# A decoder layer's self-attention with three score banks, five heads of scores ahead, and its projection one batch ahead

### What is the reference?

```python
x = x + self_attention(layernorm(x))          # 16 heads of 16, per-head layer norm of q and k, rotary angles
x = x + cross_attention(layernorm(x), ctx)    # 77 keys; softmax, then relu(out @ W1 + b1) @ W2 + b2
x = x + moe(layernorm(x))                     # 8 experts, top 2, silu(x @ w1) * (x @ w3) @ w2, hidden 512

# self_attention, for one batch
qkv = h @ w_qkv.T
q, k = layer_norm_per_head(q), layer_norm_per_head(k)
q, k = rope(q), rope(k)
out = softmax(q @ k.T / 4) @ v @ w_proj.T + b_proj
```

### What was edited?

The scores for the maxima use three banks (0, 1, 6) in turn; the attention's output projection goes to bank 5, and the turned maxima to bank 7. Five heads of scores are taken a round earlier, so that a round does slots 5 to 15 of the next batch and 0 to 4 of the one after it, in an order written out per engine. `dve_split_max` no longer negates; the sign is put on by ACT's copy to mT. SP sends the maxima rows before the residual store. In the projection PE works a batch ahead of the normalisation, ACT's widening and affine steps are those of the batch before, and the row normalisation `norm_rows` goes from DVE to ACT. The same diff renames the opening rounds of the cross-attention accordingly, without other work. Left out below: semaphore and buffer declarations, the functions `pe_round`, `act_round` and `dve_round` that are removed, the ACT round of the self-attention, the lead-in of the projection and the calls in the first cross rounds.

```diff
+SCORE_BANKS = (0, 1, 6) * 5 + (1,)
+REUSED = [next(k for k in range(1, H) if SCORE_BANKS[(slot - k) % H] == SCORE_BANKS[slot]) for slot in range(H)]
...
                 pe.wait_ge(A["stack"][r.side][slot // HALF], r.turns(LOADS, LOADS))
-            wait(pe, A["max"], r.count(H, slot - 1))
+            wait(pe, A["max"], r.count(H, slot - REUSED[slot] + 1))
             for qt in range(TT):
-                last = nc.tensor.matmul(bank[slot % 2][:, qt * keys:(qt + 1) * keys],
+                last = nc.tensor.matmul(bank[SCORE_BANKS[slot]][:, qt * keys:(qt + 1) * keys],
                                         qst[r.side][0:ROWS, h, qt * P:(qt + 1) * P],
...
-            nc.vector.tensor_scalar(mrest[:], maxes[:, :, :].rearrange("p h t -> p t h"), -1.0, None, ALU.mult)
-            for a in range(TERMS):
-                dve.drain()
-                last = nc.vector.tensor_copy(mterms[:, :, a, :], mrest[:])
-                if a < TERMS - 1:
-                    dve.drain()
-                    nc.vector.tensor_tensor(mrest[:], mrest[:], mterms[:, :, a, :], ALU.subtract)
-            last.then_inc(A["mterms"], 1)
+            whole = maxes[:, :, :].rearrange("p h t -> p t h")
+            nc.vector.tensor_copy(mterms[:, :, 0, :], whole)
+            dve.drain()
+            nc.vector.tensor_tensor(mrest[:], whole, mterms[:, :, 0, :], ALU.subtract)
+            dve.drain()
+            nc.vector.tensor_copy(mterms[:, :, 1, :], mrest[:])
+            dve.drain()
+            nc.vector.tensor_tensor(mterms[:, :, 2, :], mrest[:], mterms[:, :, 1, :], ALU.subtract
+                                    ).then_inc(A["mterms"], 1)
...
         def rows_bank(A):
-            return bank16[0 if A is C else 6]
+            return bank16[0 if A is C else 7]
 
         def pe_max_rows(pe, A, r):
             pe.wait_ge(A["mterms"], r.count(1, 1))
             if A is not C and not r.opening:
-                pe.wait_ge(a_x1, r.count(1, -1))
+                wait(pe, a_q2t, r.count(1, -2))
             for qt in range(TT):
...
                 act.wait_ge(A["aug"][1 - r.side], r.previous().turns(16 * TERMS, 16 * TERMS))
-            nc.scalar.copy(mT[:], rows_bank(A)[0:TERMS * H, 0:S]).then_inc(A["mT"], 1)
...
             pe.wait_ge(A["exp"], r.count(H // per, (g + 1) * GROUP // per))
             if half == 0:
                 wait(pe, A["attn"], r.count(2, chunk - 1))
+            if half == 0 and chunk == 1:
+                if A is not C:
+                    wait(pe, a_x1, r.count(1))
+                elif r.first:
+                    pe.wait_ge(a_x1, NB)
             for kt in range(tiles):
...
                     load(Round(1), 0)
...
             def self_round(r):
-                if r.at(1):
-                    load(r.at(1), 1)
...
+                elif not r.first:
+                    load(r.at(1), 1)
                 residual(r)
                 if r.pair is not None:
                     load_expert(r.count(1, -2))
+                if r.first:
+                    for i in range(2):
+                        sp.wait_ge(p_store[i], STORES * NB // 2)
+                    sp.wait_ge(p_vsb, NB)
                 if r.at(2):
                     load(r.at(2), 0)
                 elif r.last:
                     sp.wait_ge(A["st"], H * (NB - 1) + HALF)
                     load_cross(Round(1), 0)
+                if r.at(-2):
+                    store_queries(r.at(-2))
+                sp_max_rows(sp, *((A, r.at(1)) if r.at(1) else (C, Round(0))))
                 if r.at(-1):
                     store_residual(r.at(-1))
-                sp_max_rows(sp, *((A, r.at(1)) if r.at(1) else (C, Round(0))))
...
+                    pool.wait_ge(A["max"], r.at(1).count(H, 12))
...
                 nc.scalar.copy(qkT[r.side][:, :, 1, :, :], direct).then_inc(p_second, 1)
+
+            def norm_rows(r):
+                act.wait_ge(p_xTps, r.count(1, -1))
+                rows = x_all[:, bass.ds(r.count(TT), TT), :]
+                for tt in range(TT):
+                    tile = bass.ds(r.count(TT, tt), 1)
+                    last = nc.scalar.activation(xn[r.side][:, tt, :], rows[:, tt, :], ACT.Identity,
+                                                scale=row_rstd[:, tile], bias=row_shift[:, tile])
+                last.then_inc(p_xn, 1)
...
                                ).then_inc(s_v2, 1)
 
             def project(r):
-                if r.at(0):
+                here, before = r.at(0), r.at(-1)
+                if r.first:
                     deviations(r)
-                if r.at(0) and r.at(1):
+                    row_roots(1)
+                    act.wait_ge(p_shift, 1)
+                if before:
+                    widen(before)
+                if here and r.at(2):
+                    norm_rows(r.at(2))
+                if r.at(-2):
+                    first_term(r.at(-2))
+                if before:
+                    affine_rows(before, 0)
+                if here and not r.first:
+                    deviations(r)
+                if r.at(-2):
+                    second_term(r.at(-2))
+                if before:
+                    affine_rows(before, 1)
+                if here and r.at(2):
+                    evacuate_xT(r.at(2))
+                if here and r.at(1):
                     squares(r.at(1), 0)
-                if r.at(-1):
-                    first_term(r.at(-1))
-                if r.at(0):
-                    widen(r)
-                if r.at(-1):
-                    second_term(r.at(-1))
-                if r.at(0):
-                    affine_rows(r)
-                if r.at(0) and r.at(1):
+                if here:
+                    keep_values(r)
+                if here and r.at(1):
                     squares(r.at(1), 1)
-                if r.at(0) and r.at(2):
-                    evacuate_xT(r.at(2))
-                if r.at(0) and r.at(1):
-                    keep_values(r.at(1))
...
                 if before:
                     dve.drain()
                     dve.wait_ge(p_rot, before.count(1, 1))
                     nc.vector.tensor_tensor(direct, direct, rotated, ALU.add).then_inc(p_sum, 1)
-                if r.last:
-                    first_scores(0, 1)
-                if not here:
-                    second_scores(0, 1)
-                if here and r.at(2):
-                    norm_rows(r.at(2))
-                if before:
-                    parts = qkT[before.side]
+                if here:
                     dve.drain()
-                    dve.wait_ge(p_first, before.count(1, 1))
-                    nc.vector.tensor_tensor(direct, direct, parts[:, :, 0, :, :], ALU.subtract).then_inc(p_rest, 1)
-                if r.last:
-                    first_scores(2, 3)
-                if not here:
-                    second_scores(2, 3)
-                if here:
                     dve.wait_ge(p_wide, r.count(1, 1))
                     for qk in range(2):
                         nc.vector.tensor_tensor(normed[:, qk, :, :],
                                                 bank[QK_BANKS[r.side][qk]][:, :].rearrange("p (c s) -> p c s", c=KC),
                                                 rstd_rows[:, qk, :].unsqueeze(1).broadcast_to([P, KC, S]), ALU.mult
                                                 ).then_inc(p_n, 1)
+                if before:
+                    parts = qkT[before.side]
+                    if not here:
+                        dve.drain()
+                    dve.wait_ge(p_first, before.count(1, 1))
+                    nc.vector.tensor_tensor(direct, direct, parts[:, :, 0, :, :], ALU.subtract).then_inc(p_rest, 1)
+                if r.last:
+                    first_scores(0, 1)
+                if not here:
+                    second_scores(0, 1)
+                if here and r.at(1):
+                    invert(r.at(1))
                 if before:
                     dve.drain()
                     dve.wait_ge(p_second, before.count(1, 1))
...
+            def first_residual(r):
+                dve.wait_ge(a_proj, r.count(1, 1))
+                dve.wait_ge(a_resb, r.count(1, 1))
+                wait(dve, a_x1st[r.side], r.turns(16))
...
+                if before:
+                    dve_attn(dve, A, before, 1, a_proj, attnT)
+                coming(5, 6, 7, 8, 9)
+                sets(0)
+                if before:
+                    first_residual(before)
+                coming(10, 11, 12, 13)
+                sets(1, 2, 3)
+                if before:
+                    first_moments(before)
+                coming(14, 15)
+                sets(4, 5)
+                dve_split_max(dve, *((C, Round(0)) if r.last else (A, r.at(1))))
+                following(0, 1, 2)
+                dve_attn(dve, A, r, 0, a_proj, attnT)
+                following(3, 4)
+                if r.first:
+                    dve.wait_ge(loaded2, 16 * len(later))
```

(194 more changed lines are left out.)

167 lines of the change are left out of this document (70 added, 97 removed).

### Where does the old version spend its time?

One profiled execution on the slowest core, in us unless ns is written; L12 is line 12 of the kernel. 1 busy time (PEld: TensorE's weight loads), 2 busy tenths in 40 slices (PEclk: granted clock), 3 DMA queues, 4 the chain that ended last, 5 costly groups with the idle time before them and its releaser, 6 DMA issues.

```text
span 752.1 us, 13299 instructions
## 1 busy us (share of the span) xinstructions
PE 616.5 (82%) x3586; PEld 400.8 (53%) x3595; DVE 396.7 (53%) x1087; ACT 293.5 (39%) x586; POOL 212.7 (28%) x420
## 2 busy tenths in 40 slices
PE   5977765779888786867788887778989999999994
PEld 4766533345544444545555555545656566666663
DVE  5688895677767873545376765623452222222221
ACT  2666624345545553534243334231432222222220
POOL 2444320022121220121133444322433332233223
PEclk9999986799989996969788878798999999999998
DMA  7473354326754524442667631111243323222220
GB/s 291 147 196 107 87 154 143 96 75 197 210 178 140 169 79 99 121 120 59 174 184 199 206 95 68 58 37 44 64 110 63 50 39 47 46 37 40 40 35 10
DMA packets 73522, 81.11 MB, mean 108 GB/s; under 512 B 21808, under 2 KB 60976, under 8 KB 72320
## 3 DMA queue, kind: packets, MB, share of 16 engines
q1 hardware_dynamic: 65744, 71.42, 32.8%
q0 software_dynamic: 7152, 8.55, 6.6%
q10 hardware_dynamic: 576, 0.54, 0.2%
HBM read 51.03 MB, written 29.98 MB: 108 GB/s over the span
## 4 chain that ended last, share of the span: by engine, by line
PE 46%; DVE 13%; issue 13%; DMA 10%; SPq 5%; POOL 5%; ACT 4%; DVEq 3%; POOLq 1%; another core or an unknown queue 0%; ACTq 0%
PE bank L1957 14%; PE bank L1976 6%; PE bank L608 4%; DVE maxes L457 4%; PE bank L1822 3%; SPq L568 3%; DMA kst<-qk_terms 2%; PE bank L1834 2%; PE bank L447 2%; DMA v2pad<-v_dram 2%; POOL routed L962 2%; PE bank L580 2%; PE bank L1771 2%; PE bank L1635 2%; PE bank L1966 2%
## 5 line engine op out<-in xcount | busy, mean ns | idle before, releaser
L1957 PE MATMUL bank<-early,kst 128*128 x312 | 142.8, 601 | 8.5 <-DVE wp L1574 4.8
L457 DVE TENSOR_REDUCE maxes<-bank 128x2 f32<-128x512 f32 x128 | 80.3, 679 | 32.5 <-PE bank L447 32.2
L1957 PEld LDWEIGHTS bank<-early,kst 128*128 128x128 f32 x312 | 59.5, 193 | 69.0 <-issue 67.3
L593 ACT ACTIVATE probs<-bank 128x512 f32<-128x512 f32 x128 | 69.4, 595 | 49.6 <-PE bank L580 49.4
L447 PE MATMUL bank<-kst,qst 96*128 96x256 bf16 x256 | 49.7, 304 | 36.2 <-DVE maxes L457 23.7
L1976 PE MATMUL bank<-early,kst 128*128 x312 | 75.5, 387 | 0.1
L991 POOL DMA_INDIRECT out<-kst,tokens x39 | 61.1, 1568 | 38.9 <-issue 38.0
L1223 ACT ACTIVATE kst<-bank 128x512 f32<-128x512 f32 x39 | 23.3, 597 | 105.4 <-PE bank L1957 105.4
L1976 PEld LDWEIGHTS bank<-early,kst 128*128 128x128 f32 x312 | 57.4, 194 | 6.9 <-issue 0.5
L447 PEld LDWEIGHTS bank<-kst,qst 96*128 96x128 bf16 x256 | 22.1, 106 | 56.9 <-DVE maxes L457 37.9
L580 PE MATMUL bank<-qst,kst 99*128 99x256 bf16 x256 | 45.7, 306 | 5.5 <-DMA qst<-mT 2.8
(11 more groups left out here) (186 smaller groups left out, 1088.4 us busy)
## 6 DMA issues: line engine op xcount, KB each, us to landing
early<-in_moe SPq DMA_DIRECT2D x8, 1536.0 KB, 10.2
kst<-routed SPq DMA_DIRECT2D x39, 132.5 KB, 2.1
qst<-qk_terms SPq DMA_DIRECT2D x16, 256.0 KB, 3.5
kst<-qk_terms SPq DMA_DIRECT2D x16, 256.0 KB, 3.9
qst<-q_terms SPq DMA_DIRECT2D x16, 256.0 KB, 3.7
qk_terms<-early SPq DMA_DIRECT2D x8, 384.0 KB, 2.8
qk_terms<-early SPq DMA_DIRECT2D x24, 128.0 KB, 2.6
q_terms<-q2T SPq DMA_DIRECT2D x8, 384.0 KB, 2.9
```

The source lines that it names most:

```text
L457: nc.vector.tensor_reduce(maxes[:, HEADS[slot], :], bank[slot % 2][:, 0:TT * keys].rearrange("p (t k) -> p t k", t=TT), axis=X, op=ALU.max ...
L593: nc.scalar.activation(probs[0:size, g % 2, slot % GROUP, 0:tiles * S], bank[2 + slot % 2][0:size, 0:tiles * S], ACT.Exp).then_inc(A["exp" ...
L1957: last = nc.tensor.matmul(up_bank(r, i)[:, :], xsT[r.side][:, k, :], moe[:, bass.ds(expert, 1), at:at + HID].rearrange("p o n -> p (o n)") ...
```

### What were the times without the change?

| | us |
|---|---|
| median of 3 runs | 755.75 (749.22 to 758.65) |
| the profiled execution's own time | 753.87 |
| its span | 752.1 |
| PE busy | 616.5 (82%) |
| PEld busy (overlaps PE) | 400.8 (53%) |
| DVE busy | 396.7 (53%) |
| ACT busy | 293.5 (39%) |
| POOL busy | 212.7 (28%) |
| chain that ended last | PE 46%, DVE 13%, issue 13%, DMA 10%, SP queue 5% |

### What did the forecast say?

It took the projection as bound by a chain through GpSimd's rotation with no engine full, and self-attention by PE, nearest to full, with its waits. Gains 8 + 10 + 4 = 22 us, less 3, gave 19: 737 us, range 719 to 753.

### What happened to the run time?

The kernel now needs 3.0% less time.

The kernel after takes 734.47 us (median of 4 runs, 729.66 to 743.91) against 757.2 us before: ratio 0.9699, interval 0.9599 to 0.9798, so about 3% faster; the slowest of the four, 743.91 us, counts as a slow run and is left out of the ratio. The profiled execution took 729.66 us, span 727.8 us.

A forecast was written before the change was run, and what follows sets the result against it.

The forecast's parts named there:

- The projection: Projection stage: working a batch ahead shortens the chain through GpSimd's rotation, 1 us for each of 8 batches, 8 us.
- The third bank: Self-attention: PE runs one score further ahead, taking away half of its 20.4 us of waits for maxima, 10 us.
- The early load: Self-attention: loading both halves of batch 1 early takes away the long 7.3 us wait for keys, about 4 us net.
- The remaining key waits: Self-attention: the other waits for stacked keys stay, since the load still starts when the round before has ended.
- The forecast's way to no gain: Self-attention: key loads and round ends set the rounds, only part of the projection's gain remains, about 751 us.
- The clock: Whole sum: 3 us of the 22 us gain given back for a lower granted clock where PE is denser.

### Why was the prediction right in its time and wrong in its terms?

**The outcome.** The change was forecast at 737 us, and it measured 734.47 us, ratio 0.9699. The main cause is two things in the self-attention: an early load that removed a stop of PE, DVE and ACT in its first round (26.2 to 17.4 us), and a new order of the rounds that removed a stop in the last round (27.8 to 22.3 us) and PE's waits for maxima, most of which came back as waits for keys. Starting from the kernel before, three score banks alone gave 754.73 us (ratio 0.9976); with the second half of batch 1's keys and queries loaded early as well, 745.01 us (0.9859); with the new order of the rounds, in which five heads of scores are ahead where four were, 730.53 us (0.9653); with the new projection too, the whole change, 734.47 us (0.9699). By the ratios times 756 us that is about 2, 9 and 16 us for the first three steps, and nothing for the projection. The intervals of these ratios are 0.4 to 1 per cent to either side, so the steps are good to some us each. That the total came within 3 us of the forecast is luck: 18 of the 22 us that it added up were put on the projection and the bank, which gave 2 on this path, and the order, at which it put nothing, gave most of the rest.

**The projection, forecast at 8 us, was worth none.** The forecast took DVE, ACT and PE below their full load, found a chain through GpSimd's rotation, and counted 1 us a batch. The mechanism was right and even undersized: six batches fell from 61.2 to 52.0 us, 1.5 us a batch. The step that failed is that these microseconds go on to the end. With the projection alone changed, the kernel took 758.24 us (ratio 1.0058); with all but the projection changed, 730.53 us. The stretch behind these six batches, up to the first exponential of the self-attention, takes most of them back: 27.1 us before and 30.3 us after; 32.3 us where the projection alone was changed, 25.3 us where it alone was not. In either pair the first exponential came only 1.8 us earlier with the new projection; in the first pair 1.3 us of that is the load of ACT's table for exponentials, which the same edit moved out of the way. In the finished kernel a lead of 5.0 us is left at the end of round 0, and it goes in later stages, whose instructions are the same with either projection; why is not shown. In the stretch PE, DVE and ACT work off the scores of batch 0, the last batch's split into terms and the text values, each in its own order. The kernel after's chain of waits, in the last part of that stretch, shows what it hangs on:

```profile
104.03 1.74 PE bank L1710 x8
...
105.79 0.37 ACT early L1025
...
107.58 0.36 ACT mT L549
107.94 0.94 ACT early L993
...
109.05 1.70 DVEq L1334
...
111.19 0.88 PE bank L1710 x4
...
112.09 0.37 ACT v2pad L1025
112.46 0.95 ACT early L997
...
113.43 1.23 DVE early L1336
```

The turned maxima (mT) are copied at 107.6 us, but the first exponential comes at 117.0. DVE stands at the last batch's terms, which wait for ACT's casts (L993, L997), which stand behind ACT's copies of the text values (L1025), which wait for PE (L1710). Batch 1's first maxima come behind them on DVE, and PE does those scores ahead of the exponents. That this chain, and not the low clock of the stretch (0.68 to 0.81 in these kernels), takes the gain was read from the trace and not tried by itself.

**The third bank, forecast at 10 us from 20.4 us of waits for maxima.** The total looks right, since two banks in place of three in the finished kernel gave 741.65 us (ratio 0.9834), some 10 us more, with intervals that just overlap. But about half of the difference lies in the experts, where the instructions are the same, and the step of the forecast, that a bank more takes away half of the rounds' waits, failed. In the old order three banks alone were worth 1.8 us (754.73 us, within the measurement), and PE still waited 14.8 us for maxima in the rounds, 17.4 us with the early load as well, against 20.2 before. In the new order two banks left only 4.2 us of such waits and the same middle rounds (129.7 against 130.1 us). It is the order, with scores placed singly between exponents and values and with the fifth head ahead, that takes the waits away. The profiles place 4.7 us of difference where batch 0's sixteen scores are done in one run, and 1.1 us in round 0. But in that first place PE waited no less for maxima with three banks (15.0 us) than with two (14.3 us); it was busy for 15.9 and not 19.9 us, at a higher clock (0.78 and 0.70). So a gain of the bank through shorter waits is shown in neither order beyond some 2 us.

**The early load, forecast at 4 us net, was worth about 9 us.** The mechanism was right, its size too small. The wait of 7.3 us for keys in round 0 was there, and the forecast took only half of it for the end. With the load late again the wait came back (7.7 us), round 0 went from 17.4 to 24.0 us and the kernel to 745.64 us, 12 us more than the whole change, 4.7 of them in unchanged instructions of the experts; added to the bank layout, it took round 0 from 26.5 to 17.6 us and the kernel from a ratio of 0.9976 to 0.9859. In the kernel before, PE, DVE and GpSimd did nothing and ACT 0.6 us between 125.5 and 131.5 us, and so this wait was worth its full length. Part of the gain can be the clock: with the three banks and the old order, PE was granted 0.72 of full speed in round 0 with the wait and 0.90 without it, and its busy time there was 14.2 and 12.7 us. In the finished kernel the same pair showed 0.72 and 0.80 but no difference in busy time (15.8 and 15.6 us), since an idle stretch at the low level counts in the mean as well.

**The order of the rounds was counted at nothing and was worth about 15 us (745.01 to 730.53 us in the same comparison).** The sum had banks, load and projection, and no term for the new order, though the diff is mostly that. One part of it stands in the traces: the first cross-attention scores came right behind the last round's second exponent, and PE then stood 4.9 us for keys still on their way, with fourteen exponents behind it. In the new order they come behind the fifth exponent, the wait is 1.1 us and the last round takes 22.4 instead of 27.8 us. The other part is the waits for maxima, 17.4 to 0.5 us, of which as much again went into key waits. Of 12.6 us between these two kernels' profiles, 4.7 lie in the rounds (4.9 of gain in the last round, 2.8 in the middle ones, and a round 0 that is 3.0 us longer); 1.1 come from the load of ACT's table, which stood right before the first exponential and now stands earlier; 3.5 lie in the cross-attention, whose first rounds take over work of the last self-attention round, and 3.2 in the experts, whose instructions are the same. Why these two became shorter is not shown, and 1.8 of the 3.2 us lie in a pair of blocks that takes a different time in almost every kernel. So the step of 15 us is measured, but only the last round's 4.9 us stands out from what these stages differ by in kernels with the same instructions (5 to 8 us in the middle rounds, the cross-attention and the experts). What the fifth head ahead is worth apart from the rest of the order was not tried.

**The remaining key waits** were forecast to stay. They did more: they grew from 9.9 to 18.7 us, in 11 places, and took the place of the waits for maxima: in the six middle rounds these fell from 18.1 us to none, and the key waits rose from 1.9 to 17.5 us. The middle rounds took 7.3 us less in the two profiles, but 5.6 of that is also there in the profile of a kernel in which only the projection was changed (131.8 us instead of 137.4). The forecast's way to no gain, that the banks' gain would turn into key waits, is what happened there; the ends of the stage, round 0 and the last round, gave 8.9 and 5.4 us against it.

**The clock, forecast to give back 3 us because PE is denser, went the other way.** The windows of the kernel before already spoke against it: 0.74 where PE was busy 17.3 of 27 us, 0.93 where it was busy 21.2 of 25. The mean granted clock of whole executions was 0.881 to 0.895 in 24 executions of the kernel before, timed beside the experiments, and 0.901 to 0.906 in three of the kernel after. In the self-attention of the two profiles it rose from 0.85 to 0.91, and PE's busy time for the same work fell by 7.7 us. How much of the 7.7 us the change brought is not shown: 5.4 of them lie in the six middle rounds, and there the kernel with the projection alone changed was as short (busy 106.1 us at 0.94, where the kernel after had 106.0 at 0.93 and the kernel before 111.5 at 0.90). In the trace PE runs at one of two levels, full (2.4 GHz) or half (1.2 GHz), and the half level follows on idle time. In the kernel before, PE did nothing between 121 and 122 us; the level fell before 123, stayed low while PE was stopped from 125 to 132, and was full again by 137, after PE had worked from 132.7 on. This agrees with the Trainium skill, page "TensorE: Matmul & The Clock Gate", section "What's actually happening": "the default state is throttled, and activity releases the throttle."

### What carries over to other kernels?

Where several engines work in program order, a shorter stage can bring the first result of the next one forward by much less: look at when that comes (here 2 us earlier for a stage 9 us shorter). In this kernel one long wait in which the engines stood still was a surer gain than many short ones at a busy pair of engines, and a wait for a transfer was cut by moving the instruction that needs it a few places back. Before crediting a spare buffer with a wait, ask whether another order would remove the wait with the buffers there are. And before crediting an edit with a stage's difference between two profiles, look at the same stage in a kernel where the edit left it alone.

### What did the runs show of the hardware?

The same instructions took a different time at a different granted clock. The six middle rounds of the self-attention are the same in the kernel before and in the one with only the projection changed, and PE was idle for 25.9 and 25.7 us there; but PE was busy for 111.5 us at a clock of 0.90 in the one and for 106.1 us at 0.94 in the other. Yet the mean clock does not rank the executions of one kernel. Three of the kernel after took 729.66, 733.88 and 735.06 us at 0.906, 0.903 and 0.901, while the four of the kernel with bank layout and early load took 743.30, 743.83, 746.20 and 748.98 us at 0.894, 0.892, 0.897 and 0.900, so that there the two slowest had the highest clocks.

An unchanged stretch of the experts did not take the same time in all kernels. Two blocks of tokens that took 13.1 us in the profiles of the kernels before and after took 17.8 us with two banks in place of three, 17.7 with the late load, 16.4 with the bank layout and the early load alone, 16.2 with the bank layout alone, 14.6 with all but the projection and 14.2 with the projection alone, while two blocks behind them took 11.6 to 11.7 us in all of them. In the one looked into, PE's weight loads paused in their own instruction issue, for 3.3 us at the longest, and the same eight matmuls took 6.7 instead of 3.7 us. Each kernel was profiled once, so whether it belongs to a kernel or to an execution is open; either way it is 1 to 5 us that a comparison of totals would put down to the edit.
